# Second normalisation: halves turned by DMA transposes from SyncE instead of TensorE transposes

### Which function is being tuned?

```python
xn = _layernorm(x, axis=-1)
x = x + L0_attn(xn) + L0_ffn(xn)     # layer 0: per-token attention, quantised gated FFN (1376)
xn = _layernorm(x, axis=-1)          # the second normalisation: the one changed here
x = x + L1_attn(xn) + L1_ffn(xn)     # layer 1: 32 heads of linear attention, routed FFN (1024)
```

### Which lines change?

A subclass of the norm is used for the second normalisation. The f16 and bf16 halves are made from the rows in SBUF, before any turning, and each half is turned by a DMA transpose that SyncE issues. In layer 0 the four tiles go to steps 5, 6, 7 and 8, one each, with two pairs of row buffers; in the FFN of layer 1 to steps 1, 3, 5 and 7 with one pair. SyncE's new work stands behind the eight weight chunks of a block.

```diff
+class TurnedNorm(Norm):
+    def landed(self, tiles):
+        return 32 * tiles
+    def act_rows(self, act, g, i):
+        at, n = self.slot(g, i), g * TPB + i
...
+        if i >= 1:
+            act.wait_ge(self.lo_done, n)
+        self.nc.scalar.activation(self.xn, self.row_tile(g, i), ACT.Identity,
+                                  scale=self.small[:, 5, at:at + 1], bias=self.small[:, 6, at:at + 1]).then_inc(self.xn_done, 1)
+    def act_hi(self, act, g, i):
+        n, hi = g * TPB + i, self.pairs[i % len(self.pairs)][0]
+        act.wait_ge(self.xn_done, n + 1)
+        if i >= len(self.pairs):
+            act.wait_ge(self.xT_done, self.landed(n + 1 - len(self.pairs)))
+        self.nc.scalar.activation(hi, self.xn, ACT.Copy).then_inc(self.hi_done, 1)
+    def dve_lo(self, dve, g, i):
+        hi, lo = self.pairs[i % len(self.pairs)]
+        dve.wait_ge(self.hi_done, g * TPB + i + 1)
+        self.nc.vector.tensor_tensor(lo, self.xn, hi, ALU.subtract).then_inc(self.lo_done, 1)
+    def sp_turn(self, sp, g, i, turns):
+        n = g * TPB + i
+        hold(sp, self.lo_done, n + 1, turns)
+        if i >= 1 or isinstance(g, int):
+            hold(sp, self.xT_done, self.landed(n), turns)
+        for dst, src in zip((self.hi, self.lo), self.pairs[i % len(self.pairs)]):
+            sp.dma_start_transpose(dst[:, :, ds(n * P, P)], src).then_inc(self.xT_done, 16)
...
-    STATS1_AT, TILES1_AT = 3, {5: (0, 1), 7: (2, 3)}
+    STATS1_AT, TILES1_AT = 3, {5: (0,), 6: (1,), 7: (2,), 8: (3,)}
...
                     sp.dma_start(w1_stage[:, c % 2, :], t["w1"][:, ds(at, W1_CHUNK)]).then_inc(w1_in[c % 2], 16)
+                for i in range(TPB):
+                    norm1.sp_turn(sp, j - 1, i, sp_turns)
...
-                hold(pool, norm1.xT_done, TPB * j, pool_turns)
+                hold(pool, norm1.xT_done, norm1.landed(TPB * j), pool_turns)
...
-                    if tiles:
+                    if first and tiles:
                         n.pe_turn(pe, *tiles[0])
...
-    TILES_AT = {o: (o - 1,) for o in range(1, 1 + TPB)}
+    TILES_AT = {1: (0,), 3: (1,), 5: (2,), 7: (3,)}
...
             hw.load_out(sp, 0)
+            for i in range(TPB):
+                norm.sp_turn(sp, LAST, i, sp_turns)
...
-                        for i in tiles:
-                            pe.wait_ge(rw_done, 1)
-                            norm.pe_turn(pe, LAST, i)
-
+                pe.wait_ge(norm.xT_done, norm.landed(TPB * LAST if isinstance(j, int) else NT))
```

More of the change, by code:

```diff
@@ L128, in build @@
         w1 = dict(hi=region[:, 0:W1_COLS // 2].bitcast(F16), lo=region[:, W1_COLS // 2:].bitcast(BF16))
-        norm1 = Norm(nc, sem, "1", *norm1_small, True, None, (6, 7), bank, x_sb, xnT_hi, xnT_lo, ident)
+        norm1 = TurnedNorm(nc, sem, "1", *norm1_small, True, None, (6, 7), bank, x_sb, xnT_hi, xnT_lo, ident)
         with ExitStack() as s:
@@ L247, in dve_lo @@
                                      self.hi[:, :, tok], ALU.subtract).then_inc(self.lo_done, 1)
+class TurnedNorm(Norm):
[3 more added lines that the diff above has]
+        at, n = self.slot(g, i), g * TPB + i
+        if i == 0:
+            act.wait_ge(self.step, (g + 1) * self.STEPS)
+        if i >= 1:
[19 more added lines that the diff above has]
+            sp.dma_start_transpose(dst[:, :, ds(n * P, P)], src).then_inc(self.xT_done, 16)
 def phase_layer0(nc, t, sem, sb, bank, x_sb, xnT_hi, xnT_lo, ident, region, w1, norm1, key_dram):
@@ L271, in phase_layer0 @@
     full = [P, TPB, QD, QD]
-    norm1.xn = prob[:].rearrange("p t d e -> p (t d e)").rearrange("p (a b) -> p a b", a=2)
+    prob_rows = prob[:].rearrange("p t d e -> p (t d e)")
+    norm1.xn = prob_rows[:, 0:D]
+    norm1.pairs = [(prob_rows[:, D:D + D // 2].bitcast(F16), prob_rows[:, D + D // 2:].bitcast(BF16)),
+                   (sb("xn1_hi", [P, D], F16)[:], sb("xn1_lo", [P, D], BF16)[:])]
     short = Place(region)
@@ L964, in phase_norm1_ffn1 @@
     place = Place(y_place[:].rearrange("p t d -> p (t d)"))
-    norm.xn, norm.bank = place([P, 2, D]), [bank[7], bank[2]]
+    norm.xn, norm.pairs = place([P, D]), [(place([P, D], F16), place([P, D], BF16))]
     route_f = sb("route_f", [P, KT, NE])
@@ L1066, in sum_tokens @@
             def sum_tokens(j):
+                pool.wait_ge(norm.xT_done, norm.landed(TPB * LAST if j == 0 else NT))
                 xsums.make_early(pool, j // 2, j % 2, xsum_tmp, pool_turns)
@@ L1079, in _ @@
             add_beta(2)
-            pool.wait_ge(norm.lo_done, NT)
             sum_tokens(2)
@@ L1203, in up_part @@
                     for o in os:
-                        tiles = TILES_AT.get(o, ()) if isinstance(j, int) else ()
                         wait(pe, relu_done, OT1 * j + max(o - 1, 0))
```

### What did one profiled run look like?

One profiled execution on the slowest core, in us unless ns is written; L12 is line 12 of the kernel. 1 busy time (PEld: TensorE's weight loads), 2 busy tenths in 40 slices (PEclk: granted clock), 3 DMA queues, 4 the chain that ended last, 5 costly groups with the idle time before them and its releaser, 6 DMA issues.

```text
span 2443.1 us, 49672 instructions
## 1 busy us (share of the span) xinstructions
PE 2359.3 (97%) x15265; PEld 1264.5 (52%) x15564; DVE 1796.2 (74%) x3023; ACT 1447.0 (59%) x2480; POOL 1522.3 (62%) x1309
## 2 busy tenths in 40 slices
PE   7999989999999999999999999999999999999995
PEld 3444444444555555555555555555555555555553
DVE  8677653656777777777777777777777777777777
ACT  6345423224666666666666666666666666666663
POOL 3344335575666777766666676677776666666663
PEclk9999999999999999999999999999999999999998
DMA  8001010000332222222222222222222222222233
GB/s 258 23 24 30 26 26 1 26 17 33 82 67 60 59 66 66 69 63 63 68 59 61 65 63 66 59 59 68 66 68 64 64 66 59 61 64 63 66 85 120
DMA packets 347493, 151.18 MB, mean 62 GB/s; under 512 B 296096, under 2 KB 317600, under 8 KB 346944
## 3 DMA queue, kind: packets, MB, share of 16 engines
q1 hardware_dynamic: 345344, 146.52, 24.3%
q10 hardware_dynamic: 2112, 4.19, 0.5%
HBM read 75.13 MB, written 8.40 MB: 34 GB/s over the span
## 4 chain that ended last, share of the span: by engine, by line
PE 73%; DVE 1%; issue 1%; ACT 0%; SPq 0%; DMA 0%; DVEq 0%
PE bank L2015 46%; PE bank L2007 26%; DVE y_sum L1875 0%; DVE y_sum L2000 0%; SPq L1419 0%; ACT y_sum L1003 0%; DMA kT_lo<-region 0%; DVE y_sum L1021 0%; DVE x_sb L1849 0%; DVE x_sb L1024 0%; PE bank L2163 0%; DVE x_sb L1866 0%; DVE bank L1831 0%; ACT region L1601 0%; DVE region L1812 0%
## 5 line engine op out<-in xcount | busy, mean ns | idle before, releaser
L1875 DVE TENSOR_TENSOR y_sum<-bank,y_sum 128x512 f32<-128x512 f32 x496 | 333.5, 683 | 91.5 <-PE bank L2007 91.5
L2007 PE MATMUL bank<-ow_hi,x_sb 128*128 128x512 f16 x1024 | 388.9, 380 | 12.0 <-DVE y_sum L1875 7.4
L2015 PE MATMUL bank<-xnT_hi,w_lo 128*128 128x512 f16 x1024 | 388.1, 379 | 6.6
L1508 POOL TENSOR_TENSOR region<-region 128x512 bf16<-128x512 f32 x128 | 161.7, 1263 | 370.8 <-ACT region L1630 370.8
L2015 PE MATMUL bank<-xnT_hi,w_hi 128*128 128x512 f16 x1024 | 388.1, 379 | 3.5 <-PEq L1032 1.8
L2015 PE MATMUL bank<-xnT_lo,w_hi 128*128 128x512 bf16 x898 | 340.3, 379 | 0.0
L2015 PE MATMUL bank<-xsum_hi,w_lo 128*128 128x512 f16 x768 | 291.9, 380 | 5.0
L2015 PE MATMUL bank<-xsum_hi,w_hi 128*128 128x512 f16 x768 | 292.1, 380 | 0.2 <-ACT region L1601 0.2
L860 POOL TENSOR_TENSOR w_lo<-w_stage,w_hi 128x1792 bf16<-128x1792 f32 x64 | 229.8, 3591 | 78.2 <-ACT w_hi L856 78.1
L2015 PE MATMUL bank<-xsum_lo,w_hi 128*128 128x512 bf16 x673 | 256.1, 380 | 0.0
L1601 ACT ACTIVATE region<-bank 128x512 f32<-128x512 f32 x256 | 152.7, 597 | 162.9 <-PE bank L2015 162.9
(11 more groups left out here) (258 smaller groups left out, 5869.3 us busy)
## 6 DMA issues: line engine op xcount, KB each, us to landing
w_stage<-proj_w_dram SPq DMA_DIRECT2D x128, 256.0 KB, 2.8
ow_stage<-out_w_dram SPq DMA_DIRECT2D x32, 256.5 KB, 2.7
w_stage<-w_dram SPq DMA_DIRECT2D x24, 224.0 KB, 2.6
x_spill<-x_sb SPq DMA_DIRECT2D x4, 1024.0 KB, 4.1
x_sb<-x_dram SPq DMA_DIRECT2D x3, 1024.0 KB, 11.2
region<-gate_q_dram SPq DMA_DIRECT2D x5, 512.0 KB, 10.1
region<-up_q_dram SPq DMA_DIRECT2D x5, 512.0 KB, 9.3
region<-down_q_dram SPq DMA_DIRECT2D x5, 512.0 KB, 4.4
```

Of the source, the lines that this page charges most:

```text
L1508: nc.gpsimd.tensor_tensor(k_lo[:, b, half(n)], k_f[:, half(n)], k_hi[:, b, half(n)], ALU.subtract).then_inc(k_lo_done, 1)
L1875: nc.vector.tensor_tensor(yt, bank[C_BANK[n % 2]][:], yt, ALU.add).then_inc(y_done, 1)
L2007: mm = nc.tensor.matmul(out, w, a, start=start and n == 0, stop=stop and n == len(pairs) - 1)
L2015: mm = nc.tensor.matmul(out[:], w, a, start=n == 0 and not onto, stop=n == len(pairs) - 1, skip_group_check=onto)
```

### How long did it take before?

| what | before |
|---|---|
| median of three runs | 2444.3 us (2442.31 to 2445.22) |
| profiled execution | 2444.89 us, its span 2443.1 us |
| PE busy | 2359.3 us (97%) |
| DVE busy | 1796.2 us (74%) |
| ACT busy | 1447.0 us (59%) |
| POOL busy | 1522.3 us (62%) |
| mean granted TensorE clock | 0.99 |
| chain that ended last | PE 73%, DVE 1%, issue 1% |

### Faster or slower?

Change in run time: +0.76%.

The changed kernel took 2462.79 us (median of four runs, 2462.0 to 2465.38) and the kernel before, beside it, 2444.76 us (2442.31 to 2447.58): 1.0076 times as long, 95% interval 1.0061 to 1.0090. The change made it 18.0 us slower.

The account below looks back on a forecast made before the run. TensorE was taken to bound the kernel where the change acts. Three blocks some 6 us longer each (18 us), less about 3 us from the layer-1 FFN, were stated as about 14 us slower: 2458 us, range 2449 to 2465 us.

Parts of the forecast that it names:

- a wait added in layer 0: Layer 0, step 7: the third tile's high half waits for the first tile's transposes, landing at about 309.6.
- This step of the forecast: Layer 0: VectorE's add for step 7 at about 310.9 instead of 305.06; step 8's low-rank product from 306.16 to about 311.6.
- The second tile's wait: Layer 0, step 8: the second tile's transposes start when the first have landed, losing about another microsecond.
- The gain: TensorE's transposes: 7.4 us plus 2.4 us idle for twelve tiles, a third more for layer-1 FFN; at most 13 us back.
- The layer-1 FFN: Layer-1 FFN: tiles two steps apart, so no such wait; gives back about 3 us.
- 18 us for three blocks: Layer 0: each of three blocks some 6 us longer, the saved transposes already counted.
- The rival: Layer 0: landing early enough or slack swallows the delay, TensorE keeps most of the saving; about 2433 us, faster 0.09.

### Why was the prediction right, and where its terms were off?

The forecast was 2458 us, 2449 to 2465, slower with a chance of 0.85, on the ground that a wait added in layer 0 outweighs the transposes taken off TensorE. The measured time was 2462.8 us against 2444.8 us.

- **Main cause: a landing that stands behind loads in SyncE's list.** The high half of the third tile reuses the first tile's buffers and waits until its transposes have landed; these were issued only after the block's eighth weight load. In the last block of the changed kernel ScalarE idled 6.62 us for that landing, VectorE 8.07 us behind it and TensorE 6.72 us behind both; in each of the three blocks TensorE has one such wait, of 6.7 to 6.8 us. With nothing changed but the first two tiles' transposes issued ahead of the seventh and eighth load, the kernel took 2440.16 us, a little less than the 2442.49 us of the kernel before beside it. This step of the forecast held: TensorE's low-rank product of step 8 was foreseen to move back by 5.4 us, and the interval from that of step 7 grew by 6.83. Of the missing 1.4 us, 1.1 came from the GpSimd split that releases the last load: the forecast took its time from the kernel before, where it ended 3.32 us after the product of step 7 (301.83 to 305.15), and in the changed kernel it ended 4.45 us after it (317.43 to 321.88).

- **The second tile's wait was mis-sized, and was another thing.** The forecast added "about another microsecond" for the fourth tile, which has to wait for the second tile's transposes. The interval that it falls into, from the product of step 8 to that of step 9, grew by 2.95 us, but the fourth tile's copy began at 331.01 without a wait, right behind the scaling before it. What slowed the step was TensorE's clock: granted at 0.50 for the 5.4 us after the idle stretch, 1.2 GHz instead of 2.4. With 30 unused matmuls put into each idle stretch the clock stayed at 1.00 and step 9 took 4.43 us instead of 6.87: of the 2.95 us, 2.44 went with the slow clock and 0.51 stayed. The forecast priced the wait at its length and left out what followed an idle TensorE; a block became 8.6 us longer, not 6. The Trainium skill's page "TensorE: Matmul & The Clock Gate", section "Part 1: The HAM clock gate", says that an idle array drops to 1.2 GHz and that sustained work brings 2.4 GHz back. This trace agrees, with 0.50 and 1.00 granted and matmuls of 512 columns starting every 0.43 us and every 0.215 us.

- **The gain was an upper bound, and layer 0 paid little of it.** The forecast let at most 13 us come back from TensorE, 9.8 of it in layer 0. With the wait removed by the order of the transposes, layer 0 ended 1.2 us earlier than in the kernel before, and with the last two tiles moved to steps 9 and 10 instead, 3.8 us earlier; that kernel took 2436.93 us against 2442.49, so in this order the change was a small gain. With a tile in each of steps 5 to 8 a step takes 4.42 us, because ScalarE's scaling, its high half, VectorE's low half and its four operations of the step follow each other in a round; TensorE's shorter list (3.89 us a step) then waits for VectorE 0.2 us at a time. In the kernel before, a tile's transposes on TensorE had lengthened an interval to 4.32 or 4.33 us (the first tile's to 5.42), so intervals of 4.42 and 4.43 give nearly all of the saving back. With the third tile at step 9, behind two steps without one, the next interval stayed at 3.89 us.

- **The layer-1 FFN gave what was foreseen.** About 3 us were expected of its four tiles, two steps apart; its products span 205.7 us instead of 209.6, 3.9 us less.

- **The sum.** In the profiled executions layer 0 is 25.4 us longer, the FFN 3.9 us shorter, and the rest 1.0 us shorter, 20.5 us in all; the medians differ by 18.0 us. The forecast's own terms, 18 us for three blocks less 3 for the FFN, make 15 and not the 14 that it states; against the trace the blocks were too cheap by 7.4 us and the FFN's gain too small by 0.9, and the stated range was wide enough for both. The rival, that slack would swallow the delay and the kernel end at about 2433 us, had no room: ahead of the third tile's low half VectorE idled 8.07 us where it idled 1.33 with the transposes issued early, and of these 6.74 us 6.72 reached TensorE.

### What carries over to other kernels?

Work taken off the busiest engine is worth only what the next round of waits allows: before moving it, look for the queue that the new work stands in, what releases the entry ahead of it, and which in-order engine will have a wait for it in front of work that the busy engine needs. Here the late transfer was harmless until a reused buffer put such a wait there; issuing it ahead of the last two loads, or reusing the buffer two steps later, each removed the whole loss. And a gap on TensorE like the 6.7 us here is to be priced with the slow stretch behind it, not by its length alone.

### What did the runs show of the hardware that was not expected?

After 6.7 us without matmuls TensorE's granted clock stood at 0.50 and the following 5.4 us of work ran at half speed, which cost 2.4 us more than the same step at full clock (6.87 against 4.43 us), about a third of the gap itself; the view of waits and the busy share show nothing of it. A pair of DMA transposes of 128x512 two-byte halves held SyncE's queue for 1.2 us each, and the reader of the first tile's buffers went on 3.8 us after the first of them was issued (322.76 to 326.58).
